# Row and group of a looked-up index in one 16-bit key, one spread of the first keys, earlier loads, more chunks held for the end

### What is the reference?

```python
dense_out = jnp.maximum(dense_x @ w1 + b1, 0.0) @ w2 + b2
emb = jax.vmap(lambda t, idx: t[idx], in_axes=(0, 1), out_axes=1)(tables, sparse_x)   # 2048 x 26 x 64
interaction = jnp.concatenate([emb.reshape(emb.shape[0], -1), dense_out], axis=1)
logits = jnp.maximum(interaction @ tw1 + tb1, 0.0) @ tw2 + tb2
y = jax.nn.sigmoid(logits)
```

### Which lines change?

Row and group become one 16-bit integer, 16 times the row plus 11 minus the group (16 more for the short group). The partition's own row times 16, by exclusive or, leaves the group's number where the rows agree, and a large number elsewhere. The first table's digits are worked out alone, and one number instead of two is spread by TensorE. 54 matmuls of ones come ahead of that spread. The later part of table 0 is loaded ahead of the dense weights, the row load of table 1 moves to ScalarE's queue, and a broadcast load of rows brings one digit, 512 KB, in place of two. The keys of the next table are made two banks at a time in steps 8 and 9. Six chunks in place of four are held for the end, one after each pick.

```diff
-    FIRST_STEP, STEP, ADD, ISSUED, GATHER, LANDS = 14.5, 2.67, 0.95, 4.3, 1.28, 4.0
+    WITHIN = len(CHUNKS) - 7
+    FIRST_STEP, STEP, ADD, ISSUED, GATHER, LANDS = 11.5, 2.65, 0.95, 4.9, 1.27, 4.0
...
-        here = taken < len(CHUNKS) and allowed and FIRST_STEP + STEP * j + ADD * taken >= ISSUED + GATHER * last_gather + LANDS
+        here = j == STEPS - 1 or taken < WITHIN and allowed and \
+            FIRST_STEP + STEP * j + ADD * taken >= ISSUED + GATHER * last_gather + LANDS
...
-        STORE_STEP = 1
+        RUN_UP = 54
+        STORE_STEP = 2
+        ROWS_STEP = 4
-        KEY_STEP = 7
+        KEY_STEP = 8
...  SyncE
             for q in range(QS):
                 looked_weights(sp, q, (1, LOOKED_UP), weights_looked)
+            sp.wait_ge(rest_zeroed, 1)
+            load_table(0, EARLY[1] * GROUP_BLOCKS)
             sp.wait_ge(dense_zeroed, 2)
...
-            sp.wait_ge(rest_zeroed, 1)
-            load_table(0, EARLY[1] * GROUP_BLOCKS)
             load_table(1)
...
-                load_rows(s)
+                load_digits(sp, s, 0, row_bc[:, :, :].bitcast(f16), rows_loaded)
...  GpSimd
+            pool.memset(digits[:, :, NONE, :], 0.0).then_inc(digits_zeroed, 1)
...  ScalarE
-                act.activation(row_bc[:, ORDER[n], G1, :], group_ps[n % 3][:, :], ACT.Copy)\
-                   .then_inc(group_taken, 1)
+                act.activation(row_bc[:, ORDER[n], :], looked_ps[ORDER[n]][:, :], ACT.Copy).then_inc(keys_taken, 1)
...
-                               scale=STEEP).then_inc(made, 1)
+                               scale=-STEEP).then_inc(made, 1)
...
+                if j == ROWS_STEP:
+                    act.wait_ge(digits_stored, DMA)
+                    load_digits(act, 1, 0, row_bc[:, :, :].bitcast(f16), rows_loaded)
...  VectorE
+            def lookup_digits(first, last):
+                s = slice(first, last)
...
+                dve.tensor_scalar(groups_above[:, s, :], g_i[:, s, :], float(WHOLE), float(SPACE), ALU.is_ge, ALU.mult)
+                link(dve.scalar_tensor_tensor(key_digit[:, s, :], lo_i[:, s, :], float(SPACE), g_i[:, s, :],
+                                              ALU.mult, ALU.subtract))
+                link(dve.scalar_tensor_tensor(digits[:, s, KEY, :].bitcast(i16), key_digit[:, s, :], float(WHOLE - 1),
+                                              groups_above[:, s, :], ALU.add, ALU.add))
...
+            def key_of(s, q):
+                dve.tensor_scalar(key[:, s % 2, q * BANK:(q + 1) * BANK], row_bc[:, q, :], part_key[:, 0:1], None,
+                                  ALU.bitwise_xor).then_inc(key_ready, 1)
...
-                dve.scalar_tensor_tensor(key[:, s % 2, q * BANK:(q + 1) * BANK], row_bc[:, q, LO, :],
-                                         part_row[:, 0:1], row_bc[:, q, G1, :],
-                                         ALU.is_equal, ALU.mult).then_inc(key_ready, 1)
+                key_of(s, q)
...
-            spread_digits(LO)
-            spread_digits(G1)
+            lookup_digits(0, 1)
+            spread_keys()
             turn_table(0)
...
                 if j == 0:
+                    lookup_digits(1, LOOKED_UP)
+                if j == 1:
+                    stretch()
                     other_digits()
...
-                if s + 1 < LOOKED_UP and 0 <= g - KEY_STEP < BANKS:
-                    make_key(s + 1, g - KEY_STEP)
+                if s + 1 < LOOKED_UP and KEY_STEP <= g < KEY_STEP + 2:
+                    for q in range(2 * (g - KEY_STEP), 2 * (g - KEY_STEP) + 2):
+                        make_key(s + 1, q)
...
-                if 0 < n <= len(late_chunks):
-                    turn_chunk(late_chunks[n - 1])
-            for n in late_chunks[BANKS - 1:]:
+                turn_chunk(late_chunks[n])
+            for n in late_chunks[BANKS:]:
                 turn_chunk(n)
...  TensorE
+            def run_up():
+
+                pe.wait_ge(ones16_ready, 1)
+                for _ in range(RUN_UP):
+                    pe.matmul(looked_ps[BANKS - 1][:, 0:P], ones16[:, :], ones16[:, :], start=True, stop=True)
...
+            run_up()
+            for n in range(BANKS):
+                spread_keys(n)
             project(0)
-            for n in range(BANKS):
-                spread_digits(n)
             project(1)
...
-                if 0 < n <= len(late_chunks):
-                    add_chunk(late_chunks[n - 1])
-            for n in late_chunks[BANKS - 1:]:
+                add_chunk(late_chunks[n])
+            for n in late_chunks[BANKS:]:
                 add_chunk(n)
```

More of the change, by code:

```diff
@@ L6, in embedding_mlp_kernel @@
 def embedding_mlp_kernel(nc, dense_x, sparse_x, tables, w1, b1, w2, b2, tw1, tb1, tw2, tb2, out):
-    f32, f32r, f16, i32, u32 = mybir.dt.float32, mybir.dt.float32r, mybir.dt.float16, mybir.dt.int32, mybir.dt.uint32
+    f32, f32r, f16, i16 = mybir.dt.float32, mybir.dt.float32r, mybir.dt.float16, mybir.dt.int16
+    i32, u32 = mybir.dt.int32, mybir.dt.uint32
     ALU = mybir.AluOpType
@@ L66, in embedding_mlp_kernel @@
     STEEP = 1024.0
-    LO, G1, HH, E1, DIGITS = 0, 1, 2, 3, 4
+    SPACE = 16
+    KEY, NONE, HH, E1, DIGITS = 0, 1, 2, 3, 4
     assert GROUP_ROWS == 1024 and BLOCK == 512 and P < REST <= H * SUB
@@ L74, in embedding_mlp_kernel @@
     DENSE_STEP = 5
-    FIRST_STEP, STEP, ADD, ISSUED, GATHER, LANDS = 14.5, 2.67, 0.95, 4.3, 1.28, 4.0
+    WITHIN = len(CHUNKS) - 7
+    FIRST_STEP, STEP, ADD, ISSUED, GATHER, LANDS = 11.5, 2.65, 0.95, 4.9, 1.27, 4.0
     chunk_of_step, taken = [], 0
     for j in range(STEPS):
-        tg, pair = CHUNKS[min(taken, len(CHUNKS) - 1)]
+        tg, pair = CHUNKS[taken]
         last_gather = (tg * T4 + T4 - 1) * GATHERED + PAIRS[pair][-1] + 1
-        allowed = j > DENSE_STEP + 3 and j % GROUPS in (2, 5, 8, 11) or \
-            tg == LAST_TG and (j % GROUPS < WHOLE or j == STEPS - 1)
-        here = taken < len(CHUNKS) and allowed and FIRST_STEP + STEP * j + ADD * taken >= ISSUED + GATHER * last_gather + LANDS
+        allowed = j > DENSE_STEP + 3 and j % GROUPS in (2, 5, 8, 11) or tg == LAST_TG and j % GROUPS < WHOLE
+        here = j == STEPS - 1 or taken < WITHIN and allowed and \
+            FIRST_STEP + STEP * j + ADD * taken >= ISSUED + GATHER * last_gather + LANDS
         chunk_of_step.append(taken if here else None)
@@ L85, in embedding_mlp_kernel @@
     late_chunks = range(taken, len(CHUNKS))
-    assert all(CHUNKS[n][0] == LAST_TG for n in late_chunks)
+    assert taken == WITHIN + 1 and all(CHUNKS[n][0] == LAST_TG for n in late_chunks)
     def columns(j):
@@ L133, in embedding_mlp_kernel @@
         own_j = sb("own_j", [P, SUB])
-        spread = sb("spread", [P, 2, TILES, SUB], f16)
+        spread = sb("spread", [P, TILES, SUB], f16)
         zero = sb("zero", [P, 1])
@@ L145, in embedding_mlp_kernel @@
         part_row = sb("part_row", [P, 1])
+        part_key = sb("part_key", [P, 1], i32)
         unit = sb("unit", [P, H_TOP])
@@ L157, in embedding_mlp_kernel @@
         stretched = sb("stretched", [P, LOOKED_UP, TILES], i32)
-        whole = sb("whole", [P, LOOKED_UP, TILES])
+        groups_above = sb("groups_above", [P, LOOKED_UP, TILES], i32)
+        key_digit = sb("key_digit", [P, LOOKED_UP, TILES], i32)
+        over = sb("over", [P, LOOKED_UP, TILES])
         beyond = sb("beyond", [P, LOOKED_UP, TILES])
@@ L164, in embedding_mlp_kernel @@
         last_columns = sb("last_columns", [P, BANKS_HALF * BANK], f32r)
-        row_bc = sb("row_bc", [P, BANKS, 2, BANK], f16)
+        row_bc = sb("row_bc", [P, BANKS, BANK], i16)
         h_bc = sb("h_bc", [P, 2, BANKS, BANK], f16)
-        key = sb("key", [P, 2, B], f16)
+        key = sb("key", [P, 2, B], i16)
         emb = sb("emb", [P, BUFFERS, GATHERED, T4 * D])
@@ L188, in embedding_mlp_kernel @@
         projected_ps = [pb(f"projected_ps{k}") for k in range(2)]
-        group_ps = [hidden_ps, last_ps, projected_ps[1]]
         sparse_loaded = sem("sparse_loaded")
@@ L203, in embedding_mlp_kernel @@
         zero_ready = sem("zero_ready")
+        ones16_ready = sem("ones16_ready")
         ones_ready = sem("ones_ready")
@@ L210, in embedding_mlp_kernel @@
         spread_ready = sem("spread_ready")
-        lo_in_psum = sem("lo_in_psum")
-        group_in_psum = sem("group_in_psum")
-        group_taken = sem("group_taken")
+        keys_in_psum = sem("keys_in_psum")
+        keys_taken = sem("keys_taken")
+        digits_zeroed = sem("digits_zeroed")
         first_columns = sem("first_columns")
@@ L262, in looked_weights, with load_digits @@
             queue.dma_start(w_bd[rows, cols, q * H_TOP:(q + 1) * H_TOP], tw1_v[:, cols, :]).then_inc(loaded, DMA)
+        def load_digits(queue, s, k, to, loaded):
+            of = digits_dram[s:s + 1, k, 0:].to_broadcast([P, BANKS * 2 * BANK])\
+                .rearrange("p (q k n) -> p q k n", q=BANKS, k=2)
+            queue.dma_start(to.rearrange("p q (k n) -> p q k n", k=1), of[:, :, 0:1, :]).then_inc(loaded, DMA)
```

(106 more changed lines are left out.)

### What did one profiled run look like?

One profiled execution on the slowest core, in us unless ns is written; L12 is line 12 of the kernel. 1 busy time (PEld: TensorE's weight loads), 2 busy tenths in 40 slices (PEclk: granted clock), 3 DMA queues, 4 the chain that ended last, 5 costly groups with the idle time before them and its releaser, 6 DMA issues.

```text
span 368.9 us, 6175 instructions
## 1 busy us (share of the span) xinstructions
PE 355.4 (96%) x2166; PEld 309.6 (84%) x2166; DVE 266.9 (72%) x648; ACT 247.1 (67%) x245; POOL 272.0 (74%) x286
## 2 busy tenths in 40 slices
PE   1899999999999999999999999999999999999996
PEld 1687788888888888888888888888888888888895
DVE  8767467677877687768876877688668867886481
ACT  1869667875977587757875777578757875787300
POOL 6777777777777777777777777777777777777750
PEclk9999999999999999999999999999999999999985
DMA  8899999828942894389527962797369633232320
GB/s 209 61 283 297 250 167 296 226 27 222 324 80 25 212 329 85 24 178 328 119 28 161 320 143 27 149 295 182 28 137 328 159 56 26 26 28 28 25 22 3
DMA packets 60330, 54.51 MB, mean 148 GB/s; under 512 B 20236, under 2 KB 54924, under 8 KB 59276
## 3 DMA queue, kind: packets, MB, share of 16 engines
q1 hardware_dynamic: 48828, 45.03, 42.1%
q0 software_dynamic: 8704, 8.93, 23.4%
q10 hardware_dynamic: 2768, 0.16, 0.5%
HBM read 53.94 MB, written 0.16 MB: 147 GB/s over the span
## 4 chain that ended last, share of the span: by engine, by line
PE 90%; SPq 4%; DMA 2%; ACT 1%; DVE 1%; issue 1%; ACTq 0%
PE looked_ps L775 53%; PE projected_ps L758 25%; PE hidden_ps L798 6%; PE last_ps L798 3%; DMA table_end<-in_L_rec_tables 2%; PE looked_ps L787 2%; SPq L262 1%; PE hidden_ps L833 1%; ACT onehot L399 1%; SPq L312 1%; SPq L310 0%; DVE tableT L577 0%; PE last_ps L833 0%; SPq L270 0%; SPq L313 0%
## 5 line engine op out<-in xcount | busy, mean ns | idle before, releaser
L378 POOL DMA_INDIRECT emb<-in_L_rec_tables,row_index x272 | 268.7, 988 | 83.8 <-issue 82.6
L399 ACT ACTIVATE onehot<-key,bias 128x2048 fp32r<-128x2048 f16 (+1 forms) x111 | 216.8, 1956 | 44.0 <-PE looked_ps L775 44.0
L775 PE MATMUL looked_ps<-onehot,parts 128*128 128x512 f32 x864 | 226.6, 404 | 0.0
L775 PEld LDWEIGHTS looked_ps<-onehot,parts 128*128 128x128 f32 x864 | 155.2, 190 | 28.9 <-DVE picked_sum L613 0.9
L758 PEld LDWEIGHTS projected_ps<-w_bd,tableT 128*128 128x128 f32 (+1 forms) x936 | 117.3, 188 | 17.8 <-issue 10.7
L758 PE MATMUL projected_ps<-w_bd,tableT 128*128 128x64 f32 (+1 forms) x936 | 117.3, 269 | 8.7 <-DVE tableT L577 8.2
L577 DVE STREAM_TRANSPOSE tableT<-table 128x512 f32<-128x512 f32 x108 | 76.0, 704 | 2.2 <-DMA table_end<-in_L_rec_tables 1.8
L582 DVE COPY own<-projected_ps 128x128 f32<-128x128 f32 x108 | 29.8, 276 | 44.9 <-PE projected_ps L758 44.7
L426 ACT ACTIVATE parts<-diff 128x128 fp32r<-128x128 f32 x99 | 29.4, 297 | 30.3 <-DVE diff L587 17.7
L602 DVE TENSOR_TENSOR parts<-diff,parts 128x128 fp32r<-128x128 f32 x99 | 28.7, 290 | 19.5 <-ACT parts L426 16.8
L587 DVE TENSOR_TENSOR diff<-own 128x128 f32<-128x128 f32 x99 | 28.9, 292 | 3.1
(11 more groups left out here) (99 smaller groups left out, 77.0 us busy)
## 6 DMA issues: line engine op xcount, KB each, us to landing
table<-in_L_rec_tables SPq DMA_DIRECT2D x8, 3072.0 KB
row_bc<-digits_dram SPq DMA_DIRECT2D x8, 1024.0 KB, 5.0
h_bc<-digits_dram SPq DMA_DIRECT2D x9, 512.0 KB, 8.8
emb<-in_L_rec_tables,row_index POOLq DMA_INDIRECT x272, 4.7
e_bc<-digits_dram SPq DMA_DIRECT2D x18, 128.0 KB, 6.5
table<-in_L_rec_tables SPq DMA_DIRECT2D x1, 1536.0 KB
table<-in_L_rec_tables SPq DMA_DIRECT2D x1, 1024.0 KB, 7.5
table<-in_L_rec_tables SPq DMA_DIRECT2D x1, 512.0 KB, 4.2
```

What stands on the lines that cost most here:

```text
L378: pool.indirect_dma_start(out=emb[:, tg % BUFFERS, f, t4 * D:(t4 + 1) * D], out_offset=None, in_=rows_v, in_offset=bass.IndirectOffsetOnAx ...
L399: act.activation(onehot[:, j % SLOTS, cols], key[:, s % 2, cols], ACT.Sigmoid, bias=bias[:, g:g + 1], scale=STEEP).then_inc(made, 1)
L775: last = pe.matmul(looked_ps[q][:, :], parts[:, j % SLOTS, part, :], onehot[:, j % SLOTS, q * BANK:(q + 1) * BANK], start=g == 0 and part ...
```

### How fast was the old version?

| what | us |
|---|---|
| median of 3 runs | 371.52 |
| the profiled execution's own time | 370.71 |
| its span in the trace | 368.9 |
| TensorE busy | 355.4 (96%) |
| VectorE busy | 266.9 (72%) |
| ScalarE busy | 247.1 (67%) |
| GpSimd busy | 272.0 (74%) |
| GpSimd idle between gathers, "issue" | 82.6 |

### Did it help?

Slower: a run takes 2.6% more time than it did.

The change made the kernel slower: 380.70 us (median of 4 runs, 380.02 to 382.73) against 371.55 us, a ratio of 1.0259 with a 95% interval of 1.0217 to 1.0302. The profiled execution took 380.02 us and its span is 378.0 us, 9.1 us more than the span of before. Ratios here are formed from the undisturbed runs alone and medians from all runs, so the two differ by some tenths of a percent.

The account below looks back on a forecast made before the run. TensorE was taken to bound the kernel up to the last picks, gathers close behind. Terms of 3, 3 to 4, 2 and 2 us were counted as 8, some 5 reaching the end: 366.3 us, 80% between 363.0 and 368.8.

Parts of the forecast that it names:

- The last look-up comes some 8 us earlier: At the last look-up: the gains at the start and in the steps bring it some 8 us earlier; not all reaches the end.
- Matmuls of ones take away the half clock at the start, 3 us: At the first look-up and the projections around it: matmuls of ones ahead remove TensorE's half clock, some 3 us.
- One spread and the digits of one table bring the first look-up forward by 3 to 4 us: At the start: one spread in place of two and digits of one table alone bring the first look-up 3 to 4 us forward.
- The earlier load of table 0 gives 2 us: In the early steps: the rest of table 0, issued about 8 us earlier, removes the wait ending at 26.45 us, about 2 us.
- Two chunks leave the steps, 2 us: In the steps ahead of the last look-up: two chunks fewer there save 2 us more.
- Gathers bound the end, at some 363.8 us: At the end: the last chunk's gather lands at about 358.9 us; its remaining work ends at about 363.8, some 5 us less.
- The slow way is that the new key operations disturb the gathers: In GpSimd's stream: 16-bit key operations lengthen gathers from 1.29 to 1.31 us, adding 6 us, giving 372.9 us; slower had chance 0.05.

### Why was the prediction wrong?

The forecast was 366.3 us, faster by 5 us; the kernel took 380.7 us, slower by 9 us. The main cause is a wait that the forecast put at nothing: the row load of table 1 moved into ScalarE's queue, behind a wait for the stored digits. That store takes 12.6 us because 3 MB of table 1 go through the DMA engines at the same time; with that load held back until the digits were stored it took 3.9 us, and the kernel 372.9 us. ScalarE stands for 8.1 us, TensorE idles 5.15 us and then runs at half clock, 8.2 us in all. Putting this one load back on SyncE brought the kernel from 380.7 to 371.7 us, and the same move to ScalarE made alone in the kernel before cost 8.3 us.

The Trainium skill advises, in "DMA: Bandwidth & Descriptors", section "Rules for kernel authors", to issue a DMA early and to wait on its semaphore late. The trace agrees: the wait that stood two steps behind the store cost 8.1 us of ScalarE's time, and nothing once the store took 3.9 us. The same page says, in "Issuing engines are not separate DMA queues", that DMAs of all engines run on the same 16 DMA engines and interleave. That agrees too: issued from ScalarE, the store still took 12.6 us beside SyncE's table load.

- *The last look-up comes some 8 us earlier.* This is the step that failed: it came 6.6 us later, as the wait on ScalarE, which the sum lacks, cost 8.2 us. The gain was too large as well. Its four terms, the next four points, add up to 10 to 11 us, of which it counted 8 without saying why. With the load back on SyncE and six chunks held the last look-up started at 347.35 us in place of 348.92 us, 1.6 us earlier; with four held at 346.36 us, 2.6 us earlier. In that last trace look-up 1 was 5.1 us ahead (15.14 against 20.26 us), so half of the lead was lost in the steps. Part of that is the look-ups themselves, which took 2.09 us in place of 2.07 us: for 98 of them some 2 us, an estimate.
- *Matmuls of ones take away the half clock at the start, 3 us.* Mostly missed. They shortened the first projection from 1.94 to 1.15 us, but the granted clock had fallen to 0.50 by 9 us, and the first look-up took 3.76 us as before. In the traces of three other kernels with this start (the load of table 1 held back, four chunks held, and four held with the row load back on SyncE) the clock stayed at 1.00 there, and look-up 1 began at 15.1 us in place of 17.0 us. So the term is worth 0.8 to 2.6 us up to look-up 1, an estimate from these starts and the shorter projection. The idle time ahead of the spread doesn't tell which: it was 1.0 and 1.2 us in the two traces where the clock fell and 1.5 to 1.7 us in the three where it stayed. The reason stays open.
- *One spread and the digits of one table bring the first look-up forward by 3 to 4 us.* Right: 14.54 to 11.22 us.
- *The earlier load of table 0 gives 2 us.* VectorE's wait for the end of table 0, which ended at 26.45 us, is gone, but nothing came of it: the lead was 3.3 us at look-up 1 and 2.8 us at look-up 6. TensorE had bridged that wait; around it the look-ups of before followed each other at 2.72 to 2.84 us.
- *Two chunks leave the steps, 2 us.* Mis-sized, and its other side was left out. Up to the last look-up the matmuls of the last quarter's chunks show only 1.0 us less (1.4 us against 2.4 us). The chunks came back at the end, where TensorE is at half clock: behind the last pick 20 matmuls in place of 12, 4.51 us in place of 2.80 us. In the kernel before, six held chunks in place of four cost 1.7 us alone, and in the changed kernel with the load on SyncE 3.9 us by the medians (371.67 against 367.76 us).
- *Gathers bound the end, at some 363.8 us.* Wrong. They ended 4 us earlier than before, and in the fastest kernel of all (the row load on SyncE and four chunks held, span 364.5 us), no turn of a held chunk waited for one. That its span is near 363.8 us is chance.
- *The slow way is that the new key operations disturb the gathers.* The gathers became shorter, 988 to 972 ns, while a key operation went from 736 to 379 ns. The price set on this was off too: 366.3 and 6 us are 372.3 us, not 372.9. The slow way that happened was not named.

The two costs don't simply add. By the medians the wait on ScalarE costs 9.0 us with six chunks held (380.70 against 371.67 us), 7.0 us with four held (374.73 against 367.76 us) and 8.3 us alone in the kernel before. Six held chunks cost 6.0 us with the wait, 3.9 us without it and 1.7 us alone in the kernel before. The two figures of 7.0 and 6.0 us rest on the kernel with the wait and four held, which scatters from 368.9 to 376.43 us, and are unsure; where it isn't used, the wait is the larger cost, 9.0 against 3.9 us and 8.3 against 1.7 us. With both undone the other parts of the change gain 4.2 us on the kernel before (371.98 to 367.76 us); which of them gains how much no run separates.

### What carries over to other kernels?

Before moving a load to another engine's queue, look up how long the thing it waits for takes to land, and what that engine must deliver in the meantime: the wait for a store of 13 to 14 us was bridged while it stood on SyncE and cost 8.3 us on ScalarE. Look at the order of issue too: the same store took 12.6 us behind a large load and 6.3 us in a trace where it went out ahead of it. Work held back for the end can meet a slower TensorE: in all eight traces the granted clock fell to 0.50 at the last picks, 5.7 to 10.6 us behind the start of the last look-up, so a chunk of 1.0 us in the steps can cost 2.0 us there. A lead that is gained at the start is worth only what the last stage lets through; count it at the last step, not at the first.

### What did the runs show of the hardware?

A store of 144 KB took 12.6 to 14.7 us in the five traces that show its landing where it was issued 1.2 to 5.3 us behind a load of 3 MB, 6.3 us where it was issued 1.1 us ahead of that load, and 3.9 us where the load waited for it. The gathers of GpSimd took 987 to 989 ns in the three kernels with the old keys and 963 to 972 ns in the five with the new ones. In the trace of before, the 50 gathers that ran while a key was made took 1.04 us on average and the other 222 took 0.97 us; after the change the 21 beside a key took 0.96 us and the others 0.97 us. The other traces show the same: 1.03 and 1.05 us beside the old keys, 0.95 to 0.96 us beside the new. The Trainium skill says in "GPSIMD Engine Reference", section "Specifications", that GpSimd shares its SBUF interfaces with VectorE and contends with VectorE instructions in a 2-port mode or with two SBUF inputs. That agrees: the old key operation read two SBUF inputs and the gathers beside it were longer, and the new one reads one and they were not; no run changed the keys alone, so the cause is argued from this overlap. The eight matmuls of a look-up took 2.09 us with the new keys and mostly 2.07 us with the old ones, 206.2 us against 204.1 us for 784 of them; the reason stays open. The granted clock at the first look-up differed between traces of kernels with the same start (0.50 in two, 1.00 in three), which moves the start of look-up 1 by 1.6 to 1.8 us; what of that reaches the end was not measured.
